# Left-over values evacuated over all partitions into a compact buffer, then placed by eight DMAs

## What was changed

ACT and DVE handle a left-over chunk with one instruction each over 128 partitions, into a new buffer `v_tmp`, instead of four each over 32 partitions into `v_left`. SyncE then copies each group of 32 rows from `v_tmp` to its place in `v_left`: four DMAs for each chunk, eight for a strip, between the DMAs of the stacks and the stores of the result. TensorE waits for them ahead of the first product with the values of a strip, and ACT waits for those of the strip before ahead of its write to `v_tmp`. The column of ones lies in `v_tmp`, and `v_left` is cleared once.

```diff
+        v_tmp = sb("v_tmp", [128, QUADS // 4, 4, H, VG], F16)
...
+            def place_left(a):
+                for c in range(QUADS // 4):
+                    sp.wait_ge(v_lo, nth(a, VC, NW // 4 + c + 1))
+                    for r in range(4):
+                        rows = slice(32 * r, 32 * r + 32)
+                        sp.dma_start(v_left[rows, r, 4 * c:4 * c + 4, :, :], v_tmp[rows, c, :, :, :])\
+                          .then_inc(left_placed, 16)
...
                 stack_parts(i + 1)
+                place_left(i + 1)
                 store(i)
...
             def values(i, q):
...
+                if q == 0:
+                    pe.wait_ge(left_placed, 16 * nth(i, LEFT, LEFT))
...
         def val_views(c):
             src = ps[:, val_bank(c), 0:4 * C].rearrange("p (h d) -> p h d", d=DH)
-            k = 4 * (c - NW // 4)
-            if c < NW // 4:
-                halves = (slice(0, 128), v_main[:, 4 * c:4 * c + 4, :, :]),
-            else:
-                halves = [(slice(32 * r, 32 * r + 32), v_left[:, r, k:k + 4, :, :]) for r in range(4)]
-            for rows, v in halves:
-                v = v[rows].rearrange("p w h n -> p (w h) n")
-                yield src[rows], v[:, :, 0:DH], v[:, :, DH:2 * DH]
+            v = v_main[:, 4 * c:4 * c + 4, :, :] if c < NW // 4 else v_tmp[:, c - NW // 4, :, :, :]
+            v = v.rearrange("p w h n -> p (w h) n")
+            return src, v[:, :, 0:DH], v[:, :, DH:2 * DH]
...
-            def val(a, c):
+            def val(a, c, first):
                 act.wait_ge(v_psum, nth(a, VC, c + 1))
-                for src, hi, _ in val_views(c):
-                    last = copy(hi, src)
-                last.then_inc(v_hi, 1)
+                if c == NW // 4 and not first:
+                    act.wait_ge(left_placed, 16 * nth(a, LEFT, 0))
+                src, hi, _ = val_views(c)
+                copy(hi, src).then_inc(v_hi, 1)
...
             def val(a, c):
                 dve.wait_ge(v_hi, nth(a, VC, c + 1))
-                for src, hi, lo in val_views(c):
-                    last = tt(lo, src, hi, ALU.subtract)
-                last.then_inc(v_lo, 1)
+                src, hi, lo = val_views(c)
+                tt(lo, src, hi, ALU.subtract).then_inc(v_lo, 1)
```

More of the change, by code:

```diff
@@ L185, in metaformer @@
         f_stored = sem("f_stored_even"), sem("f_stored_odd")
-        v_psum, v_hi, v_lo = map(sem, ("v_psum", "v_hi", "v_lo"))
+        v_psum, v_hi, v_lo, left_placed = map(sem, ("v_psum", "v_hi", "v_lo", "left_placed"))
         mx_psum, mx_done, mT_psum, nm_done = map(sem, ("mx_psum", "mx_done", "mT_psum", "nm_done"))
@@ L235, in own_wait @@
             engine.wait_ge(w_loaded, 16 * N_LOADS)
+        LEFT = 4 * QUADS // 4
         H2 = H // 2
@@ L312, in _ @@
             stack_parts(0)
+            place_left(0)
             load_valid(1)
@@ L796, in proj_chunk, with filler @@
                 copy(hi, src).then_inc(pj_hi, 1)
-            def val(a, c):
+            def val(a, c, first):
                 act.wait_ge(v_psum, nth(a, VC, c + 1))
-                for src, hi, _ in val_views(c):
-                    last = copy(hi, src)
-                last.then_inc(v_hi, 1)
-            def filler(a, k):
+                if c == NW // 4 and not first:
+                    act.wait_ge(left_placed, 16 * nth(a, LEFT, 0))
+                src, hi, _ = val_views(c)
+                copy(hi, src).then_inc(v_hi, 1)
+            def filler(a, k, first=False):
                 if k < 2 * NQ:
@@ L807, in filler @@
                 elif k < 2 * NQ + VC:
-                    val(a, k - 2 * NQ)
+                    val(a, k - 2 * NQ, first)
             def maxima(a, g):
@@ L880, in _ @@
             for k in range(NF):
-                filler(0, k)
+                filler(0, k, first=True)
             max_ln1(0, lambda: None)
@@ L916, in setup @@
                 nc.vector.memset(v_main[:, :, :, VG - 2:VG], 1.0)
[L917 to L920, removed]
+                nc.vector.memset(v_left[:, :, :, :, :], 0.0)
+                nc.vector.memset(v_tmp[:, :, :, :, VG - 2:VG], 1.0)
                 dve.wait_ge(w_hi, 5)
```

## The program it belongs to

```python
qkv = einsum('oc,bchw->bohw', qkv_w, ln_c(x)) + qkv_b
qs, ks, vs = windows(8x8 of q), unfold(12x12 of k), unfold(12x12 of v)     # 6 heads of 16
attn = softmax(qs * SCALE @ ks + rel_pos_emb(qs * SCALE))
x = x + proj_w @ (attn @ vs) + proj_b
x = x + W2q @ relu(W1q @ q(ln_t(x)) + b1q) + b2q                           # fp8 operands, fp16 sums
```

## Baseline

| what | value |
|---|---|
| time, median of 3 runs (lowest to highest) | 6960.72 us (6950.01 to 6964.14) |
| the profiled execution: its time, its span | 6963.08 us, 6961.3 us |
| TensorE, matmuls busy | 5833.5 us (84%) |
| DVE busy | 5478.2 us (79%) |
| ACT busy | 4233.5 us (61%) |
| POOL busy | 2289.8 us (33%) |
| mean granted clock of TensorE | 0.932 |

### Its profile

One profiled execution on the slowest core, in us unless ns is written; L12 is line 12 of the kernel. 1 busy time (PEld: TensorE's weight loads), 2 busy tenths in 40 slices (PEclk: granted clock), 3 DMA queues, 4 the chain that ended last, 5 costly groups with the idle time before them and its releaser, 6 DMA issues.

```text
span 6961.3 us, 237219 instructions
## 1 busy us (share of the span) xinstructions
PE 5833.5 (84%) x93708; PEld 3652.7 (52%) x93708; DVE 5478.2 (79%) x9148; ACT 4233.5 (61%) x6766; POOL 2289.8 (33%) x1995
## 2 busy tenths in 40 slices
PE   5888888888888888888888888888888888888887
PEld 3554554555545555555455455554554555545544
DVE  6787787787877877877778788778787887787877
ACT  4666666666665666666666666666566666666665
POOL 1233233342332323423323234233233342332333
PEclk9999999999999999899999999999999999999999
DMA  3433433434334344343343443433433434334332
GB/s 74 77 63 70 72 65 71 71 64 77 63 71 71 64 73 70 65 74 64 72 72 65 71 72 64 77 62 72 72 65 70 73 63 77 64 71 71 66 69 48
DMA packets 333997, 478.86 MB, mean 69 GB/s; under 512 B 85672, under 2 KB 246009, under 8 KB 327074
## 3 DMA queue, kind: packets, MB, share of 16 engines
q1 hardware_dynamic: 333218, 466.18, 37.5%
HBM read 133.62 MB, written 50.33 MB: 26 GB/s over the span
## 4 chain that ended last, share of the span: by engine, by line
PE 42%; issue 20%; DVE 14%; POOL 13%; ACT 9%; SPq 1%; POOLq 0%; DVEq 0%; DMA 0%; ACTq 0%
PE ps L337 17%; POOL x_lo L1103 6%; DVE arena L991 5%; PE ps L598 5%; PE ps L618 3%; PE ps L547 3%; ACT v_left L801 3%; POOL arena L1111 2%; POOL y_sb L1123 2%; PE ps L541 2%; POOL z L1119 2%; DVE mx L968 2%; PE ps L628 2%; PE ps L472 2%; PE ps L609 2%
## 5 line engine op out<-in xcount | busy, mean ns | idle before, releaser
L968 DVE TENSOR_REDUCE mx<-ps 128x3 f32<-128x432 f32 x2048 | 1162.7, 601 | 368.3 <-PE ps L472 356.4
L1119 POOL TENSOR_TENSOR z<-y,bq 96x512 f16<-96x512 f16 x256 | 280.9, 1097 | 3488.5 <-ACT y L873 3488.5
L1111 POOL TENSOR_TENSOR arena<-arena 128x448 f16<-128x448 f32 (+1 forms) x1024 | 1215.3, 1209 | 389.5 <-ACT arena L822 387.5
L822 ACT ACTIVATE arena<-ps 128x1152 f32<-128x1152 f32 (+1 forms) x1024 | 942.0, 968 | 605.3 <-PE ps L517 592.8
L991 DVE TENSOR_TENSOR arena<-arena 128x704 f16<-128x704 f32 (+1 forms) x1024 | 1159.3, 1175 | 142.5 <-ACT arena L822 138.8
L796 ACT CAST arena<-ps 96x512 f16<-96x512 f32 (+2 forms) x1216 | 725.2, 602 | 860.1 <-PE ps L337 823.4
L946 DVE TENSOR_TENSOR arena<-ps,arena 96x512 f16<-96x512 f32 (+2 forms) x1216 | 785.3, 671 | 406.1 <-ACT arena L796 405.3
L472 PEld LDWEIGHTS ps<-k_stack,q_stack 106*64 106x64 f16 x12288 | 435.0, 114 | 1113.3 <-DVE mx L968 578.2
L472 PE MATMUL ps<-k_stack,q_stack 106*64 106x144 f16 x12288 | 705.4, 242 | 220.3 <-DVE v_left L951 173.7
L758 ACT ACTIVATE lnv<-ps,eps 96x512 f32<-96x512 f32 (+1 forms) x711 | 462.5, 650 | 473.7 <-PE ps L618 281.8
L1103 POOL TENSOR_TENSOR x_lo<-xn,x_hi 96x512 f16<-96x512 f32 (+1 forms) x455 | 468.3, 1040 | 758.6 <-ACT x_hi L783 758.6
(11 more groups left out here) (117 smaller groups left out, 12065.0 us busy)
## 6 DMA issues: line engine op xcount, KB each, us to landing
q_stack<-arena SPq DMA_DIRECT2D x1920, 64.0 KB, 2.5
k_stack<-arena SPq DMA_DIRECT2D x1152, 99.0 KB, 4.2
x_in<-in_x_strips SPq DMA_DIRECT2D x390, 192.0 KB, 2.4
x_res<-in_x_queries SPq DMA_DIRECT2D x64, 768.0 KB, 5.8
y_strips<-y_sb SPq DMA_DIRECT2D x256, 192.0 KB, 2.1
q_stack<-arena SPq DMA_DIRECT2D x768, 48.0 KB
x_in<-in_x_strips SPq DMA_DIRECT2D x65, 36.0 KB, 2.2
k_stack<-in_k_const SPq DMA_DIRECT2D x6, 371.2 KB, 7.1
```

The source lines that it names most:

```text
L822: activation(p32[q % NPS][:, cols].rearrange("p (b n) -> p b n", b=len(banks)), ps[:, banks[0]:banks[0] + len(banks), 0:H * 64], ACT.Exp). ...
L968: nc.vector.tensor_reduce(mx[g][:, 0:H * MP[g]].rearrange("p (g b h j) -> p g b h j", b=2, h=3, j=jg) [:, k // jg, half, :, k % jg], ps[:, ...
L1111: tt(p_lo[q % NPS][:, cols], p32[q % NPS][:, cols], hi[:, cols], ALU.subtract)\
```

## Measured

New time over old: 0.9584, so faster.

The kernel took 6673.02 us (median of 4 runs, 6669.35 to 6676.04) against 6962.43 us before (4 runs). The ratio is 0.9584, 95% interval 0.9567 to 0.9602: 289 us less, 4.5 us for each of 64 strips. The profiled execution has a span of 6667.5 us.

A forecast was written before the change was run, and what follows sets the result against it. ACT and DVE, working off the left-over chunks, were taken to hold each strip's feed-forward. ACT's 2.8 us and the clock's 0.5 to 0.9 gave some 3.6 us for each of 64 strips, 230 us: 6730 us, range 6680 to 6820.

The forecast's parts named there:

- The prediction's way: Whole kernel: faster, because six copies on ACT and six subtractions on DVE leave each strip; chance 0.92.
- the two terms on the path: Feed-forward of each strip: 2.8 us from ACT's shorter queue and 0.5 to 0.9 us from TensorE idling less.
- The clock's term: L618's two sums on TensorE, 2.02 us at a lowered clock: 0.5 to 0.9 us less if TensorE idles less.
- ACT's term: ACT's queue ahead of h: six copies fewer, so h, the square and the norm's sum come 2.8 us earlier.
- DVE done with the chunks about 4.4 us earlier: DVE's left-over chunks: six subtractions of 0.55 us fewer, and 1.04 us of waiting in between.
- What is won is mostly kept: Rest of the feed-forward: DVE is nearly full there, so some 3.6 us stay won for each strip.
- The eight DMAs would delay the store by 5.6 us: SyncE, behind the stacks' DMAs: eight added issues at 0.70 us each end 5.6 us later, ahead of the first store.
- POOL's late output: POOL's third output, behind the first store: may lose most of its gain, but idle time follows; counted as nothing.
- the way to be slower: SyncE's added DMAs: 2 us or more each to issue, 1.4 us lost each strip, 7050 us; slower had chance 0.04.

## Afterwards

### Why the prediction was right or wrong

The main cause of the measured 289 us: six ACT copies and six DVE subtractions went from each strip, and they stood in two queues ahead of the same stage of TensorE. ACT's stood ahead of its h copy, on which the square and the token norm's two sums on TensorE wait: h came 3.86 us behind the first copy and comes 0.76 us behind it. DVE's stood ahead of the first row-maxima units on TensorE, which waited 2.64 us for them in the strip read and now does not wait. With both waits shorter TensorE also keeps its upper clock level through that stretch: from 2.4 to 10.4 us behind the first copy the granted clock was 0.75 in the mean over the strips and is 1.00.

The runs show that both had to go. With ACT's copies in four again and DVE's subtraction whole the kernel took 6965.1 us, and with DVE's in four and ACT's whole 6902.8 us, against 6967.0 us for the kernel before. With ACT's in four and TensorE kept busy by extra matmuls it took 6879.0 us, so the clock is worth 86 us there. From that to the changed kernel, 6673.0 us, are 206 us more, with ACT's copies whole and the extra matmuls gone. This is one order of taking the parts away; in another order their sizes may differ.

- *The prediction's way, faster by ACT's and DVE's work, was right; its size, 3.6 us for each strip and 6730 us, was too small.* The measured 4.5 us put the time 7 us under the low end of 6680.
- *The step that failed is the sum of the two terms on the path, above all the clock's.* The sum was 2.8 us for ACT's queue and 0.5 to 0.9 for the clock; in the mean over the strips they measured 3.1 and 1.6. The clock's term was read from the two sums alone (2.02 us), and the slower matmuls behind them were put at nothing. Between the first h and the second, 1.6 us were won in the mean over the strips (6.00 us before, 4.37 after). With TensorE kept busy and ACT's copies still in four, 1.66 us were won in the same place, and 1.3 us for each strip over the whole run. In the strip read, the sums gave 0.92 us and the rest came from the matmuls behind them, still at the lowered clock before: the twelve of the row maxima took 0.93 us and now take 0.57, the product behind them 1.04 and 0.82.
- *ACT's term, 2.8 us as six times 0.47, was a little small too.* In the strip read, from the first copy to h it was 3.86 us and is 0.76: 3.1 us. Eight copies held ACT for 3.84 us, the two that are left for 0.83.
- *DVE done with the chunks about 4.4 us earlier: right in size (6.47 us behind the copies' start before, 1.82 now, so 4.65), and not a gain by itself.* DVE's part alone moved nothing (ratio 1.0, 0.9988 to 1.0012). It is needed all the same. ACT's part alone won 64 us: in one strip read TensorE then waited 1.51 and 0.88 us for DVE, and in 46 of 62 strips its clock was below 0.9 in that stretch, as before.
- *What is won is mostly kept, since DVE is nearly full for the rest of the feed-forward: right that it is kept, and more so than said.* In the strip read the 4.59 us at the second h are 4.59 us at the first x_lo a stage later; in the mean over the strips 4.75 us at both, and the whole strip is 4.67 us shorter. That DVE's load is the reason was not tested.
- *The eight DMAs would delay the store by 5.6 us, and POOL's late output would cost nothing: right.* They held SyncE for 5.00 us, 0.63 us each, so the way to be slower, 2 us or more each, did not come about. The first store came 5.2 us later behind the copies' start. POOL waited 230.3 us in all for the store, and with the stores put ahead of these DMAs the kernel took 6672.05 us, as the changed kernel did (6673.02).

On the clock, with ACT's copies in four and DVE's subtraction whole, the granted clock was 0.69 in a stretch in which TensorE waited 2.93 us for ACT, and 1.00 with extra matmuls there. The two sums took 2.02 and 1.10 us; the two levels are 1.2 and 2.4 GHz, and the granted clock of a stretch is a mean over them. The Trainium skill, "TensorE: Matmul & The Clock Gate", section "What's actually happening", puts it as "the default state is throttled, and activity releases the throttle"; the pair of runs agrees, 86 us apart.

On the copies, the traces give a median of 471 ns for 32 partitions before and 472 for 128 after. The Trainium skill, "Trainium Kernel Development and Optimization", section "Best Practices", says to tile to 128 partitions always; here the trace agrees: an instruction on a fourth of the partitions took the whole time.

### What to carry to other kernels

Count the instructions of an engine's queue that stand ahead of what others wait for, and see whether a few partitions are paid as all; moving the scattering of rows to a DMA with slack turns four such instructions into one. When a wait of TensorE shrinks, add what the clock gives back, and count it over every matmul in the slow stretch, not only over the first pair. Read that stretch in many strips: one strip can be an exception, as with ACT's part alone. Two engines that both queue ahead of the same stage have to shrink together: here DVE's part alone gave nothing and ACT's alone 64 us, both together 289.

### What was not expected of the hardware

Matmuls that nobody reads made a kernel 86 us faster, 1.2%: the granted clock of one stretch rose from 0.69 to 1.00 in the strips read. The mean granted clock of the run did not rise with it, 0.928 against 0.936 in the profiled executions, as it was lower later in the strip. With ACT's part alone the kernel was 64 us faster than before at a mean of 0.915, against 0.932 before. So here the mean over a run did not tell whether the clock helped; the granted clock of the one stretch did.
